# Four residual blocks over 32 images: moving one small matmul, splitting a run of DMA issues and swapping two ScalarE copies between pairs

## The edit

Three reorderings; no instruction is added or removed. On TensorE the group moments of L1's output (`norm`) follow the second chunk of `block_one` and not the first. On ScalarE the eight early copies of `f` are issued four and four, with the eviction of the fifth chunk of `f` between them; the late copies stay one run. In `first_chunk` the middle part of chunk 0 is made ahead of the eviction of the fifth logit chunk.

```diff
-        def shifted_copies(engine, s, late):
+        def shifted_copies(engine, s, late, which=range(8)):
 
             split = (2 + F_EARLY * ROWS) * FW
-            for n in range(len(COPIES)):
+            for n in which:
                 k = (n + 4 * s) % len(COPIES)
...
                     high_parts(i, 0)
+                    middle_parts(i, 0)
                     logit_sum(i, 4)
-                    middle_parts(i, 0)
                     hats(i, 1)
...
                         last.then_inc(s_fe, 1)
-                        if c + 1 in (F_EARLY, NCH):
+                        if c + 1 == F_EARLY:
                             act.wait_ge(s_fe, at(i, NCH, c + 1))
-                            shifted_copies(act, 1, c + 1 == NCH)
+                            shifted_copies(act, 1, False, range(4))
+                        elif c == F_EARLY:
+                            shifted_copies(act, 1, False, range(4, 8))
+                        elif c + 1 == NCH:
+                            act.wait_ge(s_fe, at(i, NCH, c + 1))
+                            shifted_copies(act, 1, True)
...
-                    order = [("one", 0), ("norm", 0), ("one", 1), ("one", 2), ("gate", 0), ("f", 0), ("f", 1),
+                    order = [("one", 0), ("one", 1), ("norm", 0), ("one", 2), ("gate", 0), ("f", 0), ("f", 1),
                              ("f", 2), ("f", 3), ("one", 3), ("f", 4), ("f", 5), ("one", 4), ("f", 6), ("one", 5),
                              ("one", 6)]
```

## What the kernel has to compute

```python
x = x + L0(gn(x))   # binarised 3x3 convolution
x = x + L1(gn(x))   # deformable 3x3 convolution, scale and masks from a small convolution (the "logits")
x = x + L2(gn(x))   # dynamic depthwise convolutions on f = relu(conv_w @ x + conv_b), then a fusing matmul
x = x + L3(gn(x))   # x * sigmoid gate, from the maximum and mean over channels
# x: (32, 64, 56, 56) float32
# gn: group norm of 32 groups of 2 channels: (g - mean) / sqrt(var + 1e-5)
```

## Where the time went without the edit

| | before |
|---|---|
| time, median of 3 runs | 4365.95 us (4357.55 to 4366.8) |
| the profiled execution's own time | 4367.03 us |
| its span in the trace | 4365.3 us |
| TensorE matmul busy | 3582.7 us (82%) |
| VectorE busy | 3298.4 us (76%) |
| ScalarE busy | 1317.3 us (30%) |
| GpSimd busy | 1519.0 us (35%) |
| one chunk of `block_one` on TensorE (36 matmuls), in the stretch below | 3.60 us |
| TensorE waiting for the low parts by DMA ahead of the ray stages (L1298), whole run | 44.5 us in 16 waits |

### Its profile

One profiled execution on the slowest core, in us unless ns is written; L12 is line 12 of the kernel. 1 busy time (PEld: TensorE's weight loads), 2 busy tenths in 40 slices (PEclk: granted clock), 3 DMA queues, 4 the chain that ended last, 5 costly groups with the idle time before them and its releaser, 6 DMA issues. The chain is left out here.

```text
span 4365.3 us, 79686 instructions
## 1 busy us (share of the span) xinstructions
PE 3582.7 (82%) x31952; PEld 1494.0 (34%) x31952; DVE 3298.4 (76%) x4302; ACT 1317.3 (30%) x2222; POOL 1519.0 (35%) x995
## 2 busy tenths in 40 slices
PE   4999999999999999999999999999999973245313
PEld 2433333333333434343434343434343421122100
DVE  3969696969686878787878787878786853778874
ACT  1323131313141414141413141414141411445428
POOL 2626252525353535353535353535353300000000
PEclk9999999999999999999999999999999986677755
DMA  2020202020202020202020202020202027200119
GB/s 55 22 55 22 55 22 54 23 54 21 56 21 56 20 57 20 57 20 57 20 57 20 57 20 57 20 57 20 56 13 47 15 51 115 101 19 16 53 52 386
DMA packets 103406, 218.45 MB, mean 50 GB/s; under 512 B 46672, under 2 KB 84048, under 8 KB 95272
## 3 DMA queue, kind: packets, MB, share of 16 engines
q1 hardware_dynamic: 88733, 171.52, 14.7%
q10 hardware_dynamic: 14208, 41.00, 5.4%
HBM read 74.13 MB, written 60.87 MB: 31 GB/s over the span
## 5 line engine op out<-in xcount | busy, mean ns | idle before, releaser
L1060 DVE TENSOR_TENSOR prods<-pb,windows 128x896 f32<-128x896 f32 x1792 | 1832.6, 1081 | 172.0 <-PE pb L1298 168.5
L1320 PE MATMUL po<-prods,w 64*64 64x448 f32 x14784 | 1721.3, 536 | 8.2 <-ACT taken L788 7.4
L1298 PE MATMUL pb<-parts,sel_p 64*64 64x448 bf16 x7168 | 750.3, 366 | 82.5 <-DMA parts<-low 44.5
L650 POOL TENSOR_SCALAR x_bin<-x_in,bin_s,bin_t 64x784 bf16<-64x784 f32 x240 | 715.9, 2983 | 46.6 <-issue 46.6
L1320 PEld LDWEIGHTS po<-prods,w 64*64 64x64 f32 x14784 | 621.5, 133 | 321.9 <-issue 152.2
L1298 PEld LDWEIGHTS pb<-parts,sel_p 64*64 64x64 bf16 x7168 | 221.8, 105 | 907.3 <-DVE prods L1060 700.3
L788 ACT ACTIVATE taken<-po 64x448 f32<-64x448 f32 x224 | 120.7, 539 | 1065.6 <-PE po L1320 1064.3
L1395 PE MATMUL po<-prods,wdyn 128*64 128x448 f32 x1792 | 354.9, 546 | 20.7 <-DVE x_cur L1005 9.5
L659 POOL TENSOR_TENSOR rest<-hat 64x448 f32<-64x448 f32 x112 | 127.7, 1140 | 537.7 <-ACT hat L745 537.7
L1237 PE MATMUL po<-x_bin,w 128*64 128x448 bf16 x2880 | 285.7, 354 | 0.0
L629 POOL TENSOR_TENSOR rstd<-var_eps,neg_half 128x1 f32<-128x1 f32 (+1 forms) x49 | 29.3, 599 | 689.9 <-DVE var_eps L921 687.9
(11 more groups left out here) (184 smaller groups left out, 4188.4 us busy)
## 6 DMA issues: line engine op xcount, KB each, us to landing
x_in<-in_x SPq DMA_DIRECT2D x112, 224.0 KB, 2.7
x_scratch<-x_cur SPq DMA_DIRECT2D x16, 1568.0 KB, 5.1
out<-y SPq DMA_DIRECT2D x16, 1568.0 KB, 17.4
front<-x_scratch SPq DMA_DIRECT2D x12, 1568.0 KB, 12.8
prods<-windows ACTq DMA_DIRECT2D x128, 97.5 KB, 7.8
prods<-windows SPq DMA_DIRECT2D x128, 97.5 KB, 8.1
parts<-high SPq DMA_DIRECT2D x448, 14.0 KB, 1.8
parts<-mid SPq DMA_DIRECT2D x448, 14.0 KB, 1.8
```

The costliest lines, as they stand in the source:

```text
L650: nc.gpsimd.tensor_scalar(x_bin[n][copy * C:(copy + 1) * C, 1 + r:1 + r + H // 4, 1 - copy:1 - copy + W], chunk3(x_ins[i % 2][q, :])[:, r: ...
L1060: v.tensor_tensor(duo_slots(c, t).rearrange("p h (r c) -> p h r c", c=W), pb2[(i * BC + c * NDUO + t) % 2][:, :, 0:CH] .rearrange("p h (r ...
L1298: last = mm(bank(i, n, place(t, half))[s * C:(s + 1) * C, :], sel_p[rows_of, 8 * s + t % 8, :], parts[number % 2][rows_of, t // 8, :], sta ...
L1320: last = mm(po[s != half][half * C:(half + 1) * C, 0:CH], w1[rows_of, k, :], at_q, start=q == half, stop=q == NGROUPS - 1)
```

## Measured

The edit saved 2.7% of the run time.

| | before | after |
|---|---|---|
| time, median of 4 runs each | 4364.36 us | 4247.49 us (4242.63 to 4249.81) |
| ratio | | 0.9733, 95% interval 0.972 to 0.9746 |
| the profiled execution's own time | 4367.03 us | 4249.81 us |
| TensorE matmul busy | 3582.7 us | 3531.0 us |

The account below looks back on a forecast made before the run. TensorE was taken to set the pace between ray stages, idling where an ordered instruction waits. Over 15 gaps, 15 x (1.8 + 2.46) = 64 us saved gave 4303 us, range 4282 to 4338 us.

Parts of the forecast that it names:

- The group moments behind block one's second chunk: TensorE, each gap: second chunk fills the 3.26 us idle before the moments; first f matmul starts 1.8 us earlier.
- The split of ScalarE's copies: ScalarE's eight early copies of f: fifth chunk out earlier, TensorE freed about 1 us before block three; nothing added to 1.8 us.
- The middle part ahead of the fifth logit eviction: Before the first broadcasts: middle part's issue at 1860.24 instead of 1862.70, 2.46 us a gap, inside TensorE's 2.59 us idle.
- That the gain would stay: Ray stage: VectorE and TensorE both start it earlier, so most of the 64 us was expected to stay.
- The strongest way to the other side: Copies of f land about 3 us later, last logit convolution waits for ScalarE; end at 4380 us; chance of slower 0.03.

## Review

### Why the forecast of 4303 us was wrong: the order was right, and the clock was left out

Between two ray stages lies a gap, in which TensorE works through block one, the group moments, f, block three and the logit convolutions; there are 15 of them. They show where the time went. Each entry is the distance from the end of the last tap matmul to the start of the named matmul, a mean over the 15 gaps of a trace; the middle column is the old order with extra matmuls filling TensorE's two idle holes, which keeps the clock up behind both and leaves the order as it was.

| us after the last tap matmul | before | old order, holes filled | after |
|---|---|---|---|
| first f matmul | 16.46 | 15.00 | 12.76 |
| first matmul of block three | 39.33 | 37.96 | 35.34 |
| first logit convolution | 62.35 | 61.02 | 58.45 |
| first broadcast | 87.37 | 86.29 | 81.37 |
| third broadcast, behind the last logit convolution | 92.28 | 89.20 | 84.39 |
| from there to the end of the ray stage | 127.32 | 127.25 | 127.26 |

**Main cause.** A gap is 92.28 - 84.39 = 7.89 us shorter, 15 of them 118 us, which is the 117 us measured. The change of order accounts for 89.20 - 84.39 = 4.81 us of it (72 us in all), and TensorE's clock for 92.28 - 89.20 = 3.08 us (46 us). The old order with the holes filled shows the second part by itself: 4322.83 us against 4367.68 us. It shows a little too little of it, as in 3 of its gaps the clock fell at a third hole and made 72 matmuls 1.6 us longer, 5 us in all; an estimate with these put right is 67 us for the order and 51 us for the clock. The forecast summed 4.26 us a gap, or 64 us, for order, and nothing for the clock.

**The step that failed: a hole was priced at its own length.** The forecast took the waits of 3.26 us before the group moments and 2.59 us before the first broadcast as the whole loss. The matmuls behind them ran slower as well. Behind the first hole the clock fell in 11 of 15 gaps; in one of them it was 0.72 of 2.4 GHz on average over the next 10 us, and 36 matmuls of block one took 6.14 us instead of 3.60. Behind the second it stood at 0.50, 1.2 GHz, and the last logit convolution took 4.69 us instead of 2.48; it was slow in 14 of 15 gaps before and in one after. What TensorE did before the clock fell was the same each time: it stood idle in one of those waits, or had done so until at most 1.6 us before; ahead of the convolution read here the clock fell 1.3 us into the wait of 2.59 us. The Trainium skill, TensorE: Matmul & The Clock Gate, Part 1, says that "the default state is throttled, and activity releases the throttle"; the two levels of the trace, 0.50 and 1.00, agree, and so does the kernel with the holes filled, which held 1.00 behind both and was 44.9 us faster. The Trainium skill, TensorE: Matmul & The Clock Gate, section HAM oscillation, describes waits for DMA after which the next batch of matmuls starts at the lower clock; the second hole, a wait for DMA, shows this in 14 of 15 gaps of the kernel before.

**Why one gap misled.** The forecast was read from a single gap. In it the first hole happened to cost nothing beyond itself: the first f matmul stood at 14.87 us. That was so in 4 of 15 gaps; in the other 11 it stood between 16.5 and 17.8 us. The second hole's price was in plain sight in that same gap: the last logit convolution took 4.69 us, and the others of the same 18 matmuls took 2.48; the eight broadcast matmuls ahead of it took 0.96 us instead of 0.57.

**The group moments behind block one's second chunk: right, a little undercounted.** The forecast gave 1.8 us a gap to the first f matmul. With the clock even it is 15.00 - 12.76 = 2.24 us. Most of the rest lies in the slip of the moments matmul: 0.35 us was forecast, and in the gap read it came 7.46 us after the last tap matmul instead of 7.37, 0.09 us later, since the two chunks run seamlessly in 7.01 us. The eviction of block one's second chunk frees the bank and sets the start of f, as forecast. Alone, this move took 63.7 us off.

**The split of ScalarE's copies: right that it adds nothing.** The forecast had it free TensorE by 1 us or so and counted nothing for that. It does free TensorE, by 1.7 us: block one's last chunk ends 33.77 us after the last tap matmul with it and 35.43 without it. But block three waits for the copies, which start by when f is evicted. Block three starts at 35.34 us with the split and at 35.55 us without. TensorE's wait for the copies grows from 8.8 to 34.1 us in all, of which 6.3 and 10.3 us are the last pair's. With the other two moves kept and the copies put back into one run the kernel took 4249.66 us, the change 4247.49 us: no difference that can be measured.

**The middle part ahead of the fifth logit eviction: right.** Forecast 2.46 us; in the timeline read, the wait for the low part fell from 2.59 to 0.26 us, and in the mean the stretch from block three to the first broadcast fell from 87.37 - 39.33 = 48.04 us to 81.37 - 35.34 = 46.03 us, 2.0 us. Against the filled holes it is 48.33 - 46.03 = 2.3 us. Alone, this move took 55.9 us off, of which about 2 x 15 = 30 us by order and the rest by the clock.

**That the gain would stay: right.** The ray stage behind the third broadcast takes 127.3 us in all three kernels, so what a gap saves reaches the end.

**The strongest way to the other side did not come.** It had the copies landing 3 us later and the last logit convolution waiting for ScalarE. That convolution follows the first broadcasts without a wait in all gaps. The copies came earlier with f, and nothing behind the first broadcasts grew.

### What to carry to other kernels

Price an idle hole of TensorE as the hole plus the matmuls behind it: look up the granted clock in the stretch that follows, and compare the length of the same group of matmuls there and elsewhere, over all repeats and not in one. A hole can also be filled with useless matmuls on constants as a test: what the time falls by is the clock's share at those holes, and what a better order gives comes on top. Then look whether the clock fell anywhere else. Before splitting a run of DMA issues to free an engine, ask whether the next stage waits for that engine or for the transfers themselves.

### What the runs showed of the hardware that was not expected

More matmuls made the kernel faster: 810 extra ones, 3582.7 to 3610.0 us of busy time in the trace, took 44.9 us off, or 1.1%. The hole before the group moments, 3.25 to 3.74 us long, was followed by a lower clock ahead of f in 11 gaps of 15 and by none in the other 4, which had holes of 3.25 to 3.43 us, so a single gap does not tell what a hole costs.

The filled kernel fell 6 us short of its estimate of 51 us. In 3 of its 15 gaps block three started near 39.5 us and not near 37.6, which is 3 x 1.9 = 6 us. The trace shows what happened: ScalarE's run of eight copy issues took 8.10 to 8.55 us there and not 7.45 to 7.85, TensorE waited 1.8 to 2.3 us for the evictions of f behind it and not 1.2 to 1.6, and the clock then fell to 0.50, so that 72 matmuls took 8.6 to 8.7 us and not 7.01. Why the issues took longer stays open.

Shorter waits can be followed by the lower clock as well, but rarely: in the changed kernel the last logit convolution took 4.07 us in one gap, behind a wait of 1.09 us, and 2.48 us behind a wait of 1.21 us in another. The changed kernel also has a new wait of 1.6 us on average, for the copies ahead of block three; the clock fell at it in 1 of 15 gaps, where it was longest (2.51 us).
